# Edge layers of a graph network: picked one-hots from a constant by column block, multiplied by block and made a chunk further ahead

### Which function is being tuned?

```python
def _egnn_conv(x, src, dst, edge_attr, W_msg, W_edge, W_root, b):
    msg = x[src] @ W_msg + edge_attr @ W_edge
    agg = jax.ops.segment_max(msg, dst, num_segments=x.shape[0])
    agg = jnp.where(jnp.isneginf(agg), 0.0, agg)
    return agg + x @ W_root + b
...
c1 = jax.nn.leaky_relu(_egnn_conv(X, src, dst, edge_attr, W1_msg, W1_edge, W1_root, b1))
c2 = jax.nn.leaky_relu(_egnn_conv(c1, src, dst, edge_attr, W2_msg, W2_edge, W2_root, b2))
```

### What does the change do?

The one-hots of the five picked columns lie by table block j, then by column a, and each block is made by one comparison of the source slots of all five columns with the constant j, so the tensor of block numbers is gone. TensorE takes the picked products by block, each after a wait for its slice, and tells when a slice has been read; all gathered rows are added behind them. VectorE, while it scans a chunk, makes the slices of the chunk after the next, 20 of them between the scan steps and 5 behind them. Attributes and source rows have two buffers each. The lent space is 12677 columns instead of 13125.

```diff
-LENT = 13125
+SLICES = 20
+LENT = 12677
...
-        pick = lent_columns(PICKS * J * P // 2).bitcast(F16).rearrange("p (a j e) -> p a j e", a=PICKS, j=J)
-        slot_id = lent_columns(J * P // 2).bitcast(F16).rearrange("p (j e) -> p j e", j=J)
...
+        pick = lent_columns(PICKS * J * P // 2).bitcast(F16).rearrange("p (j a e) -> p j a e", a=PICKS, j=J)
...
         own_slot = lent_columns(PICKS * P).bitcast(F16).rearrange("p (z a e) -> p z a e", z=2, a=PICKS)
-        src_row = lent_columns(PICKS * P).bitcast(I32)
-        attr = lent_columns(Q * P)
+        src_row = lent_columns(2 * PICKS * P).bitcast(I32).rearrange("p (z e) -> p z e", z=2)
...
+        attr = lent_columns(2 * Q * P).rearrange("p (z e) -> p z e", z=2)
...
+            def load_attr(z, row):
+                sp.dma_start(attr[:, z, :], ea[row, :]).then_inc(s_attr[z], 16)
+
+            def load_src(z, columns):
+
+                sp.dma_start(src_row[:, z, :], src_t[columns].unsqueeze(0).to_broadcast([P, PICKS * P])
+                             ).then_inc(s_src_row[z], 16)
...
-                        load_src(slice(PICKS * P, 2 * PICKS * P))
+                        for z in range(2):
+                            load_src(z, slice(z * PICKS * P, (z + 1) * PICKS * P))
+                            load_attr(z, slice(z * P, (z + 1) * P))
+                if n == 0:
+                    for z in range(2):
+                        sp.wait_ge(s_own, z + 1)
+                        load_src(z, slice((z + 2) * PICKS * P, (z + 3) * PICKS * P))
...
                         sp.wait_ge(s_amul, it * 2 + (n * NCH + z + 1))
-                        load_attr(bass.ds(it * (2 * P) + (z + 1) * P, P))
-                        sp.wait_ge(s_own, it * 2 + (n * NCH + z + 2))
-                        load_src(bass.ds(it * (2 * PICKS * P) + (z + 2) * PICKS * P, PICKS * P))
+                        load_attr(z, bass.ds(it * (2 * P) + (z + 2) * P, P))
+                        sp.wait_ge(s_own, it * 2 + (n * NCH + z + 3))
+                        load_src(z, bass.ds(it * (2 * PICKS * P) + (z + 4) * PICKS * P, PICKS * P))
                         store(it, z, 0)
                         store(it, z, 1)
...
+            for z in range(2):
+                sp.wait_ge(s_attr[z], 16 * (NCH + 1))
+                sp.wait_ge(s_src_row[z], 16 * (NCH + 2))
...
-            pool.iota(slot_id, [[1, J], [0, P]], base=0, channel_multiplier=0, allow_small_or_imprecise_dtypes=True)
...
                     for z in range(2):
                         bank = PS[4 * z:4 * z + NQ]
 
-                        pe.wait_ge(s_attr, it * 32 + 16 * (n * NCH + z + 1))
+                        pe.wait_ge(s_attr[z], it * 16 + 16 * (n * (NCH // 2) + 1))
                         pe.wait_ge(s_scan, it * (2 * CH) + (SCANNED + n * T + (z - 1) * CH))
                         for i in range(Q):
                             for q in range(NQ):
                                 rows = slice(q * DE, (q + 1) * DE)
-                                mm = pe.matmul(bank[q][:, i * D:(i + 1) * D], attr[rows, i * P:(i + 1) * P],
+                                mm = pe.matmul(bank[q][:, i * D:(i + 1) * D], attr[rows, z, i * P:(i + 1) * P],
                                                wattr[rows, 1, :], start=(i == 0), stop=False)
                         mm.then_inc(s_amul, 1)
+                        for j in range(J):
+                            pe.wait_ge(s_pick, it * (2 * J) + ((n * NCH + z) * J + j + 1))
+                            for a, t in enumerate(PICKED):
+                                q, i = divmod(t, Q)
+                                for k in range(2):
+                                    mm = pe.matmul(bank[q][:, i * D:(i + 1) * D], pick[:, j, a, :], parts[:, j, k, :],
+                                                   start=False, stop=False)
+                            mm.then_inc(s_free, 1)
                         for q in range(NQ):
                             f = FETCHES[q]
-                            for i in range(f, Q):
-                                a = FIRST_PICK[q] + i - f
-                                pe.wait_ge(s_pick, it * (2 * PICKS) + ((n * NCH + z) * PICKS + a + 1))
-                                for j in range(J):
-                                    for k in range(2):
-                                        pe.matmul(bank[q][:, i * D:(i + 1) * D], pick[:, a, j, :], parts[:, j, k, :],
-                                                  start=False, stop=False)
                             pe.wait_ge(s_gat[z][q], it * (16 * f) + 16 * f * (n * (NCH // 2) + 1))
                             for k in range(2):
                                 mm = pe.matmul(bank[q][:, 0:f * D], ident16,
...
                 with act.Fori(0, NCH // 2) as it:
                     for z in range(2):
 
+                        act.wait_ge(s_pick, it * (2 * J) + J * (n * NCH + z + 1))
+                        own(z, it * 16 + 16 * (n * (NCH // 2) + 2))
+
                         for q in range(NQ):
                             f = FETCHES[q]
                             act.wait_ge(s_gat[z][q], it * (16 * f) + 16 * f * (n * (NCH // 2) + 1))
                         index(z, bass.ds(it * (2 * CH) + (z + 2) * CH, CH))
 
-                        act.wait_ge(s_pick, it * (2 * PICKS) + PICKS * (n * NCH + z + 1))
-                        own(z, it * 32 + 16 * (n * NCH + z + 3))
-
...
             def own(z, loaded):
-                act.wait_ge(s_src_row, loaded)
-                act.activation(own_slot[:, z, :, :].rearrange("p a e -> p (a e)"), src_row, ACT.Identity,
+                act.wait_ge(s_src_row[z], loaded)
+                act.activation(own_slot[:, z, :, :].rearrange("p a e -> p (a e)"), src_row[:, z, :], ACT.Identity,
...
@@ -962,40 +969,50 @@
                     block_step(b).then_inc(s_dep, 1)
                 dve.wait_ge(s_dep, group_done(k, g))
 
-            def one_hots(z, a, first, last):
-
-                return dve.tensor_tensor(
-                    pick[:, a, first:last, :],
-                    own_slot[:, z, a, :].unsqueeze(1).to_broadcast([P, last - first, P]),
-                    slot_id[:, first:last, :], ALU.is_equal)
+            def one_hots(z, j):
+
+                return dve.tensor_scalar(pick[:, j, :, :].rearrange("p a e -> p (a e)"), own_slot[:, z, :, :].rearrange("p a e -> p (a e)"), float(j), None,
+                                         ALU.is_equal).then_inc(s_pick, 1)
+
+            def scan_step(n, it, z, t):
+                q, i = divmod(t, Q)
+                dve.wait_ge(s_scan, it * (2 * CH) + (SCANNED + n * T + z * CH + t))
+                dve.scalar_tensor_tensor(running[:, t, :], running[:, (t - 1) % CH, :],
+                                         reset[:, bass.ds(it * (2 * CH) + z * CH + t, 1)],
+                                         PS[4 * z + q][:, i * D:(i + 1) * D], ALU.add, ALU.max).then_inc(s_scan, 1)
+
+            def chunk(n, it, z, ahead):
+
+
+                slices = range(J) if ahead else []
+                if ahead:
+                    dve.wait_ge(s_own, it * 2 + (n * NCH + z + 3))
+                for t in range(CH):
+                    if t % Q == 0:
+                        q = t // Q
+                        dve.wait_ge(s_msg, it * (2 * NQ) + (n * NCH * NQ + (z + 2) * NQ + q + 1))
+                        if q % 2 == 0:
+
+                            dve.wait_ge(s_run[q // 2], it * 32 + 16 * (n * NCH + z + 1))
+                    scan_step(n, it, z, t)
+                    for j in slices[t * SLICES // CH:(t + 1) * SLICES // CH]:
+                        dve.wait_ge(s_free, it * (2 * J) + ((n * NCH + z + 1) * J + j + 1))
+                        one_hots(z, j)
+                for j in slices[SLICES:]:
+                    dve.wait_ge(s_free, it * (2 * J) + ((n * NCH + z + 1) * J + j + 1))
+                    one_hots(z, j)
 
             def edges(n, finish):
                 v(dve.memset(running[:, CH - 1, :], -BIG))
-                with dve.Fori(0, NCH // 2) as it:
+                dve.wait_ge(s_own, n * NCH + 2)
+                for j in range(J):
+                    dve.wait_ge(s_free, n * NCH * J + j + 1)
+                    one_hots(1, j)
+                with dve.Fori(0, NCH // 2 - 1) as it:
                     for z in range(2):
-                        for q in range(NQ):
-                            dve.wait_ge(s_msg, it * (2 * NQ) + (n * NCH * NQ + (z + 2) * NQ + q + 1))
-                            if q % 2 == 0:
-
-                                dve.wait_ge(s_run[q // 2], it * 32 + 16 * (n * NCH + z + 1))
-                            bank = PS[4 * z + q]
-                            for i in range(Q):
-                                t = q * Q + i
-
-                                dve.wait_ge(s_scan, it * (2 * CH) + (SCANNED + n * T + z * CH + t))
-                                dve.scalar_tensor_tensor(running[:, t, :], running[:, (t - 1) % CH, :],
```

(52 more changed lines are left out.)

### What did one profiled run look like?

One profiled execution on the slowest core, in us unless ns is written; L12 is line 12 of the kernel. 1 busy time (PEld: TensorE's weight loads), 2 busy tenths in 40 slices (PEclk: granted clock), 3 DMA queues, 4 the chain that ended last, 5 costly groups with the idle time before them and its releaser, 6 DMA issues.

```text
span 1506.8 us, 49118 instructions
## 1 busy us (share of the span) xinstructions
PE 1217.7 (81%) x20221; PEld 1146.5 (76%) x20221; DVE 1069.6 (71%) x2491; ACT 243.9 (16%) x545; POOL 714.3 (47%) x674
## 2 busy tenths in 40 slices
PE   1089989868989888998479898999899339879898
PEld 0078889658879788888368888888788339879898
DVE  7699735559888988889328888788888684663322
ACT  0477541320000000000130000000000010000201
POOL 4400000037777777777547777777777540000000
PEclk9999989959999999999659999999999769999999
DMA  5300050014444444434223444444443440000000
GB/s 131 102 2 1 10 213 8 30 51 127 129 119 134 118 136 117 136 113 133 60 70 110 119 134 119 134 119 131 123 133 110 140 147 2 2 1 1 1 8 27
DMA packets 58800, 131.88 MB, mean 88 GB/s; under 512 B 16636, under 2 KB 19181, under 8 KB 57709
## 3 DMA queue, kind: packets, MB, share of 16 engines
q1 hardware_dynamic: 36860, 94.01, 18.3%
q0 software_dynamic: 21872, 36.91, 11.7%
HBM read 78.65 MB, written 52.21 MB: 87 GB/s over the span
## 4 chain that ended last, share of the span: by engine, by line
POOL 33%; PE 29%; issue 15%; DVE 11%; DMA 9%; ACT 1%; POOLq 1%; SPq 0%; DVEq 0%; ACTq 0%
POOL HL L442 31%; PE psall L616 17%; DMA HL<-y_d,idx_ring 7%; PE psall L652 4%; DVE X L1165 3%; DVE X L1164 3%; PE psall L683 2%; POOL A L442 2%; PE psall L633 2%; PE psall L547 1%; PE psall L687 1%; DVE G L920 1%; DMA A<-dst_rows,weights 1%; ACT XT L774 1%; PE psall L558 1%
## 5 line engine op out<-in xcount | busy, mean ns | idle before, releaser
L442 POOL DMA_INDIRECT HL<-y_d,idx_ring x572 | 622.1, 1088 | 226.3 <-issue 224.2
L683 PE MATMUL psall<-G,A 128*128 128x96 f16 x13000 | 617.9, 211 | 0.0
L683 PEld LDWEIGHTS psall<-G,A 128*128 128x128 f16 x13000 | 601.4, 101 | 10.9 <-issue 1.2
L967 DVE TENSOR_TENSOR A<-A 128x768 f16<-128x768 f16 (+3 forms) x837 | 566.9, 678 | 0.0
L986 DVE SCALAR_TENSOR_TENSOR A<-A,reset,psall 128x96 f32<-128x96 f32 x832 | 253.3, 304 | 117.8 <-PE psall L687 110.1
L616 PE MATMUL psall<-HL,A 128*128 128x192 f16 x3125 | 268.3, 250 | 56.1 <-DMA A<-lent_d 40.6
L616 PEld LDWEIGHTS psall<-HL,A 128*128 128x128 f16 x3125 | 266.7, 139 | 57.0 <-DMA A<-lent_d 40.9
L951 DVE TENSOR_REDUCE G<-psall 128x96 f32<-128x192 f32 x125 | 43.4, 356 | 163.8 <-PE psall L616 162.8
L687 PE MATMUL psall<-HL,A 128*128 128x288 f16 (+1 forms) x416 | 82.5, 280 | 85.1 <-DMA HL<-y_d,idx_ring 83.1
L801 ACT ACTIVATE idx_ring<-src_i 128x16 int32 (+1 forms) x54 | 11.5, 215 | 758.3 <-DMA HL<-y_d,idx_ring 758.3
L687 PEld LDWEIGHTS psall<-HL,A 128*128 128x128 f16 x416 | 26.3, 98 | 99.7 <-DMA HL<-y_d,idx_ring 98.0
(11 more groups left out here) (190 smaller groups left out, 695.7 us busy)
## 6 DMA issues: line engine op xcount, KB each, us to landing
run_d<-A SPq DMA_DIRECT2D x104, 384.0 KB
A<-in_src_t SPq DMA_DIRECT2D x54, 320.0 KB
A<-in_edge_attr SPq DMA_DIRECT2D x53, 256.0 KB
HL<-y_d,idx_ring POOLq DMA_INDIRECT x572
lent_d<-A SPq DMA_DIRECT2D x1, 6562.5 KB, 22.3
A<-lent_d SPq DMA_DIRECT2D x5, 1312.5 KB, 5.7
X<-in_x SPq DMA_DIRECT2D x2, 1200.0 KB, 6.1
y_d<-G SPq DMA_DIRECT2D x10, 240.0 KB, 2.0
```

The costliest lines, as they stand in the source:

```text
L442: return pool.indirect_dma_start(out=dest, out_offset=None, in_=table, in_offset=bass.IndirectOffsetOnAxis(ap=index, axis=0))
L683: pe.matmul(bank[q][:, i * D:(i + 1) * D], pick[:, a, j, :], parts[:, j, k, :], start=False, stop=False)
L967: return dve.tensor_tensor(pick[:, a, first:last, :], own_slot[:, z, a, :].unsqueeze(1).to_broadcast([P, last - first, P]), slot_id[:, fir ...
```

### What were the times without the change?

| what | before |
|---|---|
| time, median of three runs (range) | 1512.51 us (1510.73 to 1516.15) |
| the profiled execution: own time, span of its trace | 1508.66 us, 1506.8 us |
| busy: TensorE, VectorE, ScalarE, GpSimd | 1217.7, 1069.6, 243.9, 714.3 us |
| the chain that ended last: GpSimd, TensorE, issue, VectorE, DMA | 33%, 29%, 15%, 11%, 9% of the span |
| gathers for the chunks (L442, 572 of them) | 622.1 us busy, 1088 ns each, 226.3 us idle before them |
| picked products on TensorE (L683, 13000) | 617.9 us busy |
| attribute products (L673, 1664) | 65.2 us busy |
| gathered rows added (L687, 416) | 82.5 us busy, 85.1 us idle before them |
| one-hots on VectorE (L967, 837) | 566.9 us busy, 678 ns each |
| scan steps on VectorE (L986, 832) | 253.3 us busy, 304 ns each |

### What was expected?

The prediction took GpSimd's gathers to bound the edge layers: 52 chunks saving 1.2 us each, about 60 us, plus a few us from lead-in and tail, less some waits, gave 1453 us, range 1434 to 1482.

### What happened to the run time?

New time over old: 0.951, so faster.

The kernel after took 1439.83 us (median of four runs, 1435.26 to 1441.25) against 1512.11 us for the kernel before on the same chip: 0.951 of it, 95% interval 0.948 to 0.954. The profiled execution has a span of 1439.4 us where that of before had 1506.8 us.

The account below looks back on a forecast made before the run.

Parts of the forecast that it names:

- GpSimd bounds the edge layers: In full stretches of the edge layers GpSimd is busy 70 of 90 us, idle only for issue, waiting for no engine.
- An overlapping comparison lengthens a gather by about what is left of it: Gathers starting inside a VectorE one-hot of L967 last longer by its remainder; 1.385 us each with issue, against 1.24 us shortest.
- At most 0.3 us: In the new kernel's edge layers, the longest that VectorE's slices would hold a starting gather.
- Gathers of 0.97 us and chunks of 14.0 us: Expected edge-layer gather time after the change, 1.27 us with issue, and the resulting time for a chunk's 11 gathers.
- the 60 us forecast: Saving expected in the two edge layers: 52 chunks at 1.2 us each, about 60 us.
- A shorter lead-in and tail add a few: Before and after the layers' gathers: no one-hots behind the last scan and less lent space save a few us more.
- the waits at a chunk's end would take some back: At each chunk's end, where all gathered rows are now added, waits would cost part of the gain; no size given.
- TensorE as the next limit, with 13.5 us a chunk: In the edge layers, TensorE needs about 13.5 us a chunk: matmuls 11, attributes 1.1, gathered adds 1.3.
- VectorE at 0.23 us a slice: Each constant comparison lasts about 0.3 us, costs 0.23 us after overlap; VectorE needs 9.3 us a chunk.
- The way to a slower kernel named as the strongest: Constant comparison no faster, VectorE and TensorE holding each other to 15.5 us a chunk, 1528 us; chance of slower 0.04.
- Slices made a chunk ahead keep TensorE from waiting: TensorE's 25 new waits a chunk should be met already, since slices are made a chunk ahead.
- the chunk's term: The edge layers' chunk falls from 15.2 to 14.0 us, 1.2 us saved in each of 52 chunks, about 60 us.

Follow-up runs that it names:

- before, two inputs at the slow rate: The kernel before, each one-hot piece comparing half its columns with a float32 constant tensor in SBUF instead of all with float16: 1512.51 us, 1.001 of before.

### Why was the prediction right, and which terms were off?

The main cause of the gain: VectorE's one-hots, made by comparing two tensors in SBUF, kept the gathers that started meanwhile waiting, and GpSimd's gathers set the pace of the edge layers; the comparison with a constant, in short slices, nearly ends that. In the profiles the gathers' busy time fell from 622.1 to 553.3 us, 68.8 us, and the two layers got 68.0 us shorter. With the old order kept and VectorE kept as busy by reductions of one tensor, which leave out the one-hots and write hardly anything, the gathers fell to 539.8 us and the kernel took 1426.76 us, less than the 1439.83 us of the whole change. With the two-tensor comparison in the new order they rose to 708.8 us and the kernel to 1590.2 us. The new order with the old comparison is thus no gain but a loss. That the second input is what holds the gathers, and not that the one-hots write more than the reductions, is not separated by these runs; that scan steps, which read one tensor in SBUF and write 96 columns each, held none beside the reductions speaks for the input, while slices with the constant, which have one input too and write all their columns, still held some gathers.

The first row's time is that beside the four test kernels; beside the kernel after it was 1512.11 us.

| kernel | gathers busy, us (mean ns) | both layers, first to last gather, us | time, us |
|---|---|---|---|
| before | 622.1 (1088) | 793.1 | 1511.61 |
| before, two inputs at the slow rate | 624.7 (1092) | 795.7 | 1512.51 |
| before, reductions of one tensor | 539.8 (944) | 711.6 | 1426.76 |
| after | 553.3 (967) | 725.2 | 1439.83 |
| after, one chunk less ahead | 551.1 (963) | 723.0 | 1436.83 |
| after, two-tensor comparison | 708.8 (1239) | 880.6 | 1590.2 |

In every row the layers take 171 to 172 us more than the gathers' busy time, which is the 0.30 us of issue between 572 gathers. So what shortens the gathers shortens the layers one for one.

Point by point:

- GpSimd bounds the edge layers: right, before and after. Its idle time before gathers, nearly all issue, stayed at 226 us.
- An overlapping comparison lengthens a gather by about what is left of it: right in the kernel before, and the traces make it sharper. Of its gathers that start 0.1 to 0.5 us into a comparison (122 between 340 and 680 us), the end lies on average 0.82 us behind the comparison's end, where a free gather takes 0.94 us. So, as an estimate, it runs 0.12 us before it is held, and loses that much less.
- "At most 0.3 us" of hold in the new kernel: right for all gathers but one. Those that start right with a slice lose nothing (171 of them took at most 0.97 us), those that start 0.04 to 0.15 us into one lose up to 0.15 us (69 of them), but the first gather met 25 slices in a row and took 3.81 us. With the two-tensor comparison in the new order the rule was far too mild: 47 gathers were held through seven comparisons in a row, to 3.36 or 3.37 us.
- Gathers of 0.97 us and chunks of 14.0 us: measured 0.967 and 14.0 us. The chunk before was 15.3 us, not 15.2, so the layers gave 68 us instead of the 60 us forecast. That the gathers' mean came out to the digit is partly luck: the forecast had no term for where in a slice a gather starts, and nearly half of those that start in one (171 of 377) start in its first 0.03 us and go free.
- "A shorter lead-in and tail add a few": half wrong. The lead-in gave 4.6 us. The tails cost 1.9 and 4.9 us, since all gathered rows of the last chunk are now added at its end and the scan steps follow in one piece (16 of them in 5.79 us in the first layer). In the second, TensorE's picked products also ended 1.7 us after the last rows had landed. That the waits at a chunk's end would take some back was foreseen, but not that they turn the tails into a loss. The step that counted the tails as a gain failed.
- TensorE as the next limit, with 13.5 us a chunk: near. Two terms were a little small: the page of before has 65.2 us of attribute products and 82.5 us of added rows, 1.25 and 1.59 us a chunk instead of 1.1 and 1.3. In the kernel after, the three groups are busy 580.8, 67.1 and 60.6 us, 13.6 us for each of the 52 chunks, still under the gathers' 14.0.
- VectorE at 0.23 us a slice: close. In a run of 25 slices at the start, 5.98 us, one costs 0.24 us, where 25 two-tensor comparisons in the same place took 10.15 us, 0.41 us each. The way to a slower kernel named as the strongest was a comparison no faster than before, with TensorE and VectorE holding each other up, at 1528 us. The comparison with a constant is faster, so it didn't come about; with the two-tensor comparison in the new order the kernel took 1590.2 us, and all of its layers' extra time is in the gathers' durations.
- Slices made a chunk ahead keep TensorE from waiting: nothing hung on it. With one chunk less ahead the kernel took 1436.83 us.

The median lies 13 us under the forecast of 1453 us and inside its range. About 8 us of that is the chunk's term; the pair of profiled executions differs by 67.4 us and the pair of medians by 72.3 us, and the 5 us between them lie in the scatter of runs: the profiled execution of before was 3.5 us under its median, that of after 1.4 us over its own.

The Trainium skill bears on this in "SBUF — State Buffer", section "Who interferes with whom": a VectorE instruction with at most one SBUF input and outside the two-port modes doesn't contend with GpSimd, `tensor_reduce` never does on trn2, and `tensor_tensor` with both inputs in SBUF contends with GpSimd's reads. The runs agree: 944 ns a gather beside reductions, 1092 ns beside a slow comparison of two tensors, with the same busy time of VectorE. The same section has `tensor_scalar` in a two-port mode contend too. The runs agree only in part, and don't show in which mode the slices ran: 70 of the 572 gathers of the kernel after took over 1.0 us, and these had started in the first 0.2 us of a slice, but the 171 that started in its first 0.03 us took 0.946 us on average, hardly more than the shortest.

### What carries over to other kernels?

When GpSimd issues gathers back to back, look at what VectorE runs when each starts. In the kernel before, all 322 gathers that started later than 0.03 us into a comparison of two SBUF tensors and over 0.2 us ahead of its end took over 1.0 us. Seven such comparisons in a row mostly held a gather to the end of the seventh (3.37 us instead of 0.94 us). Prefer an operand that is a constant, or an operation with one SBUF input, and keep such instructions short and apart. A new order that moves all waits to a chunk's end pays for it once in every tail.

### What did the runs show of the hardware?

- A held gather ends 0.82 us on average (0.81 to 0.87, over the 122 above) behind the end of the VectorE instruction that held it: 703.35 + 1.72 against 703.24 + 1.01 in the kernel before, 507.02 + 3.37 against 506.67 + 2.90, the end of a run of seven, with the two-tensor comparison in the new order. The scan step, which reads one tensor in SBUF and one in PSUM, didn't hold any beside the reductions: the 159 gathers between 340 and 680 us that started in one took 0.94 us on average, none over 0.96 us.
- Whether a gather is held depends on where in the instruction it starts. In the kernel after, the 171 gathers that started in the first 0.03 us of a slice took at most 0.97 us, all 69 that started 0.04 to 0.15 us into one took 1.00 to 1.09 us, and the 90 that started 0.20 us or more into one took at most 0.96 us. It is so with the two-tensor comparison too: in the new order, 19 of 20 gathers that started in its first 0.03 us took under 0.96 us, and all 52 that started 0.05 to 0.20 us into it took over 1.1 us. Why the first 0.03 us are free is open.
- A run of instructions without gaps can hold a gather to its end, but needn't. In the kernel after, the first gather started within a run of 25 slices (315.63 to 321.61) and took 3.81 us; its end, 322.47, is again 0.86 us behind. With the slices made one chunk less ahead, 73 of 83 gathers that started in seven slices without a gap took at most 0.96 us. What decides between the two is open: with that kernel, a gather that started 0.28 us into such a run took 2.27 us in one chunk and 1.09 to 1.10 us in nine others.

```profile
318.66 3.81 POOL L449 DMA_INDIRECT HL<-y_d,idx_ring  x1 [34.67 <-issue]
```

```profile
315.63 5.98 DVE L974 TENSOR_SCALAR A<-A 128x640 f16<-128x640 f16 x25
```

- The hold goes the other way as well: the 33 slices between 340 and 680 us of the kernel after that started 0.6 to 0.7 us into a gather took 0.44 us on average, where the median slice takes 0.33 us, and ended on average 0.14 us behind the gather. The slice at 663.09 took 0.50 us in this way; the gather that held it began at 662.49:

```profile
662.49 0.94 POOL L449 DMA_INDIRECT HL<-y_d,idx_ring  x1 [0.30 <-issue]
...
663.09 0.50 DVE L974 TENSOR_SCALAR A<-A 128x640 f16<-128x640 f16 x1 [0.25 <-PE psall L687]
```
